# Order of the first loads, a first weight piece in halves, and a ring of eight slots

## The edit

- The ring has eight slots rather than six; the two new ones lie behind the other tiles, in space that a descriptor scratch of 8192 bytes leaves free.
- SyncE requests x, the first half of `q0`, its second half, `q1`, the transposed context, and then all other pieces of the ring, and only then the norm weights, indices and zero points. Before, the context was second, and two of the six pieces stood behind the indices and zero points.
- ScalarE calls its exponential once at the start, then splits x, the two halves of `q0`, `q1`, and only then the context. VectorE follows in that order.
- TensorE's first query products wait for the halves one by one, and one of the ten matmuls that run ahead of the transposes is gone.

```diff
--- before.py
+++ after.py
@@ -46,7 +46,8 @@
 
 KINDS = ("q0", "q1", "kv", "o0", "o1")
 PW = 1024
-RING = 6
+RING = 8
+DMA_SCRATCH = 8192
 
 
 def pieces_in_order():
@@ -82,7 +83,7 @@
 
 
 def build_program():
-    nc = bass.Bass("TRN2", target_bir_lowering=False)
+    nc = bass.Bass("TRN2", target_bir_lowering=False, dynamic_dma_scratch_size=DMA_SCRATCH)
 
     def inp(name, shape, dt=F32):
         return nc.dram_tensor(name, shape, dt, kind="ExternalInput").ap()
@@ -124,7 +125,7 @@
 
         wq = at(0, "wq", [P, 2, 2, KT, 512], F32R)
         wkv = at(32768, "wkv", [P, 2, KT, 2 * HD], F32R)
-        ring = at(49152, "ring", [P, RING, PW])
+        ring = [at(o, f"ring{n}", [P, PW]) for n, o in enumerate([49152 + 4 * PW * k for k in range(6)] + [211584, 215680])]
         qn = at(73728, "qn", [P, G * HD])
         kn = at(75776, "kn", [P, NB, HD])
         qT = at(76800, "qT", [P, NB, G, T])
@@ -196,9 +197,10 @@
         rstat = at(204544, "rstat", [P, 4])
 
 
-        s_const = sem("s_const")
+        s_const, s_table = sem("s_const"), sem("s_table")
         s_x, s_ctxT, s_norm, s_small_in = sem("s_x"), sem("s_ctxT"), sem("s_norm"), sem("s_small_in")
         s_raw = sems("s_raw", RING)
+        s_raw_first, s_hi_first, s_lo_first = sem("s_raw_first"), sem("s_hi_first"), sem("s_lo_first")
         s_bn, s_rstd, s_xn, s_byr = sem("s_bn"), sem("s_rstd"), sem("s_xn"), sem("s_byr")
         s_tx, s_xhi, s_xlo, s_chi, s_clo, s_nw = (sem(f"s_{n}") for n in ("tx", "xhi", "xlo", "chi", "clo", "nw"))
         s_hi, s_lo = ({k: sem(f"s_{part}_{k}") for k in ("q0", "q1", "kv")} for part in ("hi", "lo"))
@@ -246,7 +248,7 @@
             return w_in["kv"][u] if kind == "kv" else w_in[kind[0]][u, int(kind[1])]
 
         def piece_raw(kind, u):
-            return ring[:, PIECE_AT[kind, u] % RING, :]
+            return ring[PIECE_AT[kind, u] % RING][:, :]
 
         def piece_part(kind, u, part):
             if kind == "kv":
@@ -400,20 +402,22 @@
             sp.dma_start(piece_raw(kind, u), piece_dram(kind, u)).then_inc(s_raw[n % RING], 16)
 
         def sp_first(sp):
+            half = slice(0, PW // 2)
             sp.dma_start(xacc[:, :], x_in).then_inc(s_x, 16)
+            sp.dma_start(piece_raw("q0", 0)[:, half], piece_dram("q0", 0)[:, half]).then_inc(s_raw_first, 16)
+            half = slice(PW // 2, PW)
+            sp.dma_start(piece_raw("q0", 0)[:, half], piece_dram("q0", 0)[:, half]).then_inc(s_raw[0], 16)
+            sp_piece(sp, 1)
             sp.dma_start(xn[:, :].rearrange("p (k b t) -> p k b t", k=KT, b=NB), ctxT_in).then_inc(s_ctxT, 16)
-            for n in range(3):
+            for n in range(2, RING):
                 sp_piece(sp, n)
             sp.dma_start(normw[:, 0:2], norm_in).then_inc(s_norm, 16)
-            sp_piece(sp, 3)
             sp.wait_ge(s_const, 4)
             sp.dma_start(idx_raw[:, 0:8], gu_idx_in).then_inc(s_idx_in, 16)
             sp.dma_start(idx_raw[:, 8:16], dn_idx_in).then_inc(s_idx_in, 16)
             sp.dma_start(idx_raw[0:DOWN_ROWS[2], 16:20], dn_idx2_in).then_inc(s_idx_in, 16)
             sp.dma_start(z_raw[0:z_rows, :], z_in).then_inc(s_z_in, 16)
             sp.dma_start(z_scl[0:z_rows, :], zs_in).then_inc(s_z_in, 16)
-            for n in range(4, RING):
-                sp_piece(sp, n)
             sp.dma_start(packed[:, 0, :], gu_q_in[0]).then_inc(s_packed[0], 16)
 
         def sp_zero_points(sp):
@@ -473,7 +477,7 @@
 
         def pe_latents(pe):
             pe.wait_ge(s_const, 3)
-            pe_keep_clock(pe, b_tp, 10)
+            pe_keep_clock(pe, b_tp, 9)
             pe.wait_ge(s_xn, 1)
             for kt in range(KT):
                 mm = pe.transpose(b_tq[:, kt * P:(kt + 1) * P], qn[:, kt * P:(kt + 1) * P], ident[:, :])
@@ -491,7 +495,11 @@
             if j != 1:
                 need(pe, s_qn, j)
             for kt in range(KT):
-                if kt % 2 == 0:
+                if j == 0 and kt == 0:
+                    pe.wait_ge(s_lo_first, 1)
+                elif j == 0 and kt == 1:
+                    pe.wait_ge(s_lo["q0"], 1)
+                elif kt % 2 == 0:
                     pe.wait_ge(s_lo[f"q{kt // 2}"], j + 1)
                 for n, (l, r) in enumerate(PASSES):
                     mm = pe.matmul(query_bank(j)[:, :], kvT[:, l, kt, 1:3, :], wq[:, j % 2, r, kt, :],
@@ -837,12 +845,18 @@
 
         def act_first(act):
 
+            act.wait_ge(s_const, 1)
+            act.activation(rstat[:, 3:4], half_neg[:, 0:1], ACT.Exp).then_inc(s_table, 1)
+            act.wait_ge(s_tx, 1)
+            act.activation(kvT[:, HI, :, 1:3, :], b_tq[:, :].rearrange("p (k b t) -> p k b t", k=KT, b=NB), ACT.Copy).then_inc(s_xhi, 1)
+            w = PW // 2
+            act.wait_ge(s_raw_first, 16)
+            act.activation(piece_part("q0", 0, HI)[:, 0:w], piece_raw("q0", 0)[:, 0:w], ACT.Copy).then_inc(s_hi_first, 1)
+            piece_landed(act, "q0", 0)
+            act.activation(piece_part("q0", 0, HI)[:, w:PW], piece_raw("q0", 0)[:, w:PW], ACT.Copy).then_inc(s_hi["q0"], 1)
+            piece_hi(act, "q1", 0)
             act.wait_ge(s_ctxT, 16)
             act.activation(kvT[:, HI, :, 0::3, :], xn[:, :].rearrange("p (k b t) -> p k b t", k=KT, b=NB), ACT.Copy).then_inc(s_chi, 1)
-            piece_hi(act, "q0", 0)
-            act.wait_ge(s_tx, 1)
-            act.activation(kvT[:, HI, :, 1:3, :], b_tq[:, :].rearrange("p (k b t) -> p k b t", k=KT, b=NB), ACT.Copy).then_inc(s_xhi, 1)
-            piece_hi(act, "q1", 0)
             piece_hi(act, "kv", 0)
             piece_hi(act, "q0", 1)
 
@@ -1041,14 +1055,17 @@
             dve.wait_ge(s_x, 16)
             ln_stats(dve, 0, xacc)
             ln_apply(dve, 0, qn[:, :], xacc[:, :])
+            dve.wait_ge(s_xhi, 1)
+            dve.tensor_tensor(kvT[:, LO, :, 1:3, :], b_tq[:, :].rearrange("p (k b t) -> p k b t", k=KT, b=NB),
+                              kvT[:, HI, :, 1:3, :].bitcast(F32), ALU.subtract).then_inc(s_xlo, 1)
+            for half, ready, done in ((slice(0, PW // 2), s_hi_first, s_lo_first), (slice(PW // 2, PW), s_hi["q0"], s_lo["q0"])):
+                dve.wait_ge(ready, 1)
+                dve.tensor_tensor(piece_part("q0", 0, LO)[:, half], piece_raw("q0", 0)[:, half],
+                                  piece_part("q0", 0, HI)[:, half].bitcast(F32), ALU.subtract).then_inc(done, 1)
+            piece_lo(dve, "q1", 0)
             dve.wait_ge(s_chi, 1)
             dve.tensor_tensor(kvT[:, LO, :, 0::3, :], xn[:, :].rearrange("p (k b t) -> p k b t", k=KT, b=NB),
                               kvT[:, HI, :, 0::3, :].bitcast(F32), ALU.subtract).then_inc(s_clo, 1)
-            piece_lo(dve, "q0", 0)
-            dve.wait_ge(s_xhi, 1)
-            dve.tensor_tensor(kvT[:, LO, :, 1:3, :], b_tq[:, :].rearrange("p (k b t) -> p k b t", k=KT, b=NB),
-                              kvT[:, HI, :, 1:3, :].bitcast(F32), ALU.subtract).then_inc(s_xlo, 1)
-            piece_lo(dve, "q1", 0)
             piece_lo(dve, "kv", 0)
             piece_lo(dve, "q0", 1)
             dve_indices(dve)
```

## The computation

```
x = x + xattn(layernorm(x), ctx)
kv = concat([context, latents], axis=1)
q = latents @ Wq;  k = kv @ Wk;  v = kv @ Wv     # 32 query heads, 8 key/value heads of 128
q, k = rms_norm(q, q_norm_w), rms_norm(k, k_norm_w)
out = softmax(q k^T / sqrt(128)) v @ Wo
x = x + ffn_4bit(layernorm(x))                   # scales gathered by g_idx
x = x + channel_attention(ctx, layernorm(x), ctx)
x = x + lora_mixture_ffn(x)
```

## The kernel as it stood

| what | before |
|---|---|
| time, median of three runs | 199.35 us (199.29 to 209.1) |
| profiled execution | 197.78 us, span of its slowest core 196.2 us |
| TensorE busy | 173.2 us (88%) |
| VectorE, ScalarE, GpSimd busy | 131.0, 103.4, 83.4 us |
| 0 to 12.3 us | TensorE busy 6.11 us, clock 1.00, DMA share 0.72 |
| 12.3 to 20 us | TensorE busy 7.70 us, clock 0.78, DMA share 1.01 |
| 40 to 60 us | TensorE busy 19.75 us, DMA share 0.82 |
| 60 to 80 us | TensorE busy 18.57 us, DMA share 0.92 |
| 80 to 100 us | TensorE busy 19.82 us, DMA share 0.83 |

### Its profile

The page is one execution under the profiler, slowest core; times in us unless marked ns, Lnnn a source line. Parts: engine busy times, 40 slices in busy tenths (PEclk is TensorE's granted clock), DMA queues, the critical chain, the costliest instruction groups (busy, mean ns, idle before and its releaser), DMA issues.

```text
span 196.2 us, 3471 instructions; the slowest of 8 cores (193.5 to 196.2 us)
## 1 busy us (share of the span) xinstructions
PE 173.2 (88%) x951; PEld 134.2 (68%) x951; DVE 131.0 (67%) x201; ACT 103.4 (53%) x273; POOL 83.4 (42%) x102
## 2 busy tenths in 40 slices
PE   6649979899999799999999989988999993969993
PEld 6449768759678388694875438866988772756772
DVE  1386747589698795887937795999995366514231
ACT  0574856777958569786472451253458345520310
POOL 1102773753442703623288704860052469972000
PEclk9987999999999999999999999999999999699999
DMA  4899999666989889399899714830066000000001
GB/s 130 243 304 335 316 317 299 217 218 183 240 295 318 318 213 345 134 259 351 294 248 346 253 54 74 317 132 4 0 214 267 0 5 2 0 0 5 0 0 53
DMA packets 11349, 35.84 MB, mean 183 GB/s; under 512 B 2186, under 2 KB 3164, under 8 KB 10946
## 3 DMA queue, kind: packets, MB, share of 16 engines
q1 hardware_dynamic: 9218, 27.16, 42.6%
q0 software_dynamic: 2112, 8.46, 14.8%
HBM read 35.22 MB, written 0.39 MB: 181 GB/s over the span
## 4 chain that ended last, share of the span: by engine, by line
PE 42%; DMA 13%; DVE 12%; issue 12%; POOL 12%; ACT 6%; DVEq 1%; SPq 1%; POOLq 0%; ACTq 0%
DMA ring<-wo 9%; PE bank L497 8%; PE bank L561 7%; PE bank L510 5%; PE bank L664 4%; DMA ring<-wq 4%; POOL lora_w_lo L369 3%; POOL pr L1297 2%; PE bank L627 2%; DVE wkv L272 2%; PE bank L552 2%; PE bank L463 1%; DVE dn_raw L338 1%; POOL rms L1389 1%; PE bank L833 1%
## 5 line engine op out<-in xcount | busy, mean ns | idle before, releaser
L561 PE MATMUL bank<-ring,aoT 128*128 128x512 f32 x64 | 29.8, 598 | 3.0 <-DMA ring<-wo 1.6
L497 PE MATMUL bank<-wq,kvT 128*128 128x512 f32 x96 | 25.3, 415 | 3.6 <-DVE kvT L1049 3.6
L510 PE MATMUL bank<-wkv,kvT 128*128 128x256 f32 x192 | 25.6, 290 | 0.4 <-DVE wkv L272 0.4
L510 PEld LDWEIGHTS bank<-wkv,kvT 128*128 128x128 f32 x192 | 24.3, 193 | 1.0 <-issue 0.6
L497 PEld LDWEIGHTS bank<-wq,kvT 128*128 128x128 f32 x96 | 18.2, 197 | 8.0 <-issue 4.3
L272 DVE TENSOR_TENSOR wq<-ring,wq 128x1024 fp32r<-128x1024 f32 x16 | 19.5, 1218 | 4.0 <-ACT wq L268 3.8
L561 PEld LDWEIGHTS bank<-ring,aoT 128*128 128x128 f32 x64 | 11.2, 190 | 14.7 <-issue 14.6
L463 PE MATMUL bank<-ident 128*128 128x128 f32 x104 | 17.0, 312 | 2.9 <-POOL idx_raw L1366 2.0
L268 ACT ACTIVATE wq<-ring 128x1024 fp32r<-128x1024 f32 x16 | 16.9, 1066 | 3.8 <-DMA ring<-wq 3.8
L463 PEld LDWEIGHTS bank<-ident 128*128 128x128 f32 x104 | 14.8, 218 | 5.6 <-issue 5.6
L369 POOL TENSOR_TENSOR lora_w_lo<-lora_raw,lora_w_hi 128x512 fp32r<-128x512 f32 x12 | 16.1, 1359 | 2.3 <-ACT lora_w_hi L359 2.3
(11 more groups left out here) (170 smaller groups left out, 354.6 us busy)
## 6 DMA issues: line engine op xcount, KB each, us to landing
ring<-wq SPq DMA_DIRECT2D x16, 512.0 KB, 9.1
ring<-wo SPq DMA_DIRECT2D x16, 512.0 KB, 7.7
ring<-wkv SPq DMA_DIRECT2D x8, 512.0 KB, 8.2
lora_raw<-ldown SPq DMA_DIRECT2D x1, 1024.0 KB, 6.3
lora_raw<-worgT SPq DMA_DIRECT2D x1, 1024.0 KB, 6.8
lora_raw<-lup SPq DMA_DIRECT2D x1, 1024.0 KB, 8.8
packed<-gu_q SPq DMA_DIRECT2D x2, 344.0 KB, 9.6
xacc<-x SPq DMA_DIRECT2D x1, 256.0 KB, 3.2
```

Of the source, the lines that this page charges most:

```text
L497: mm = pe.matmul(query_bank(j)[:, :], kvT[:, l, kt, 1:3, :], wq[:, j % 2, r, kt, :], start=(kt == 0 and n == 0), stop=(kt == KT - 1 and n ...
L510: mm = pe.matmul(b_kv[:, b * 256:(b + 1) * 256], kvT[:, l, kt, 2 * b:2 * b + 2, :], wkv[:, r, kt, :], start=(kt == 0 and n == 0), stop=(kt ...
L561: mm = pe.matmul(b_res[:, :], aoT[j % 2][:, h, :, :], piece_raw(kind, j)[:, (h % 2) * D:(h % 2 + 1) * D], start=False, stop=(j == UNITS - ...
```

## On the chip

Change in run time: +1.9%.

The kernel became slower: the ratio of the changed kernel to the kernel before is 1.0194, 95% interval [1.0136, 1.0253], against a prediction of 196.4 / 199.35 = 0.985. The two executions of the changed kernel that count took 202.17 and 203.41 us, beside 199.11 to 199.35 us before (executions in which one die ran slower, at a lower granted clock, are left out of all times and ratios, and where the profile of one is read, it is read on the other die).

A forecast was written before the change was run, and what follows sets the result against it. TensorE was taken to bound the attention stage, busy for 173 of 196 us. An earlier start (1.5 us) plus fewer output-piece waits (1.4 us) gave 2.9 us: 199.35 becomes 196.4 us, range 194.0 to 199.0.

The forecast's parts named there:

- The first query product near 10.3 us: At the start: x copied first and a half weight piece sufficing start the query products about 2.0 us earlier than 12.29.
- the key/value products about 1.5 us earlier: At the start: key/value products began at 16.42, their weights were ready at 14.94, so the gain there is about 1.5 us.
- The eight slots save 1.4 of TensorE's 1.6 us of waits for output pieces: Attention stage: output pieces requested two pieces sooner; of TensorE's direct waits of 1.6 us, 1.4 us counted as gain.
- As many bytes stand ahead of that piece as before: Key/value weight piece at the start: its readiness, 14.94 us before, barely moves, limiting the gain there to about 1.5 us.
- should simply move forward, so little is given back: Stages after the attention: they follow it and move forward, with little of the 2.9 us given back.
- The strongest way to the other side is the halved scratch: GpSimd's gathers: scratch holding one only costs near 6.7 us, time 203.2 us or more; slower overall was given 0.06.

## Afterwards

### Why the prediction was wrong

The main cause of the 1.9% loss: the change moved the requests for the feed-forward's indices behind 4.5 MB of other loads, rather than 2.5 MB. They landed at about 20.8 us, VectorE stood 5.28 us waiting for them with unit 1's weights behind, and TensorE waited 4.62 us and then ran six products at the lower clock in 2.60 rather than 1.55 us. With the requests for indices, norm weights and zero points put back ahead of the last four weight pieces, and nothing else altered, the kernel took 0.9905 [0.9873, 0.9937] of the time before. With all requests left where the change put them and only the dependent work (VectorE's index and norm-weight arithmetic, GpSimd's first gather) moved later, it took 0.9923 [0.9893, 0.9954].

Step by step, as the prediction put it:

- The first query product near 10.3 us, and the key/value products about 1.5 us earlier, held back by their weights. Right. They began at 10.43 (12.29 before) and at 14.63 (16.42 before). The forecast did not price the clock, which helped: before, the twelve first products came after a wait of 3.55 us and took 4.34 us, with a granted clock of 0.50 from 14.0 to 16.6 us; in the changed kernel the two halves took 1.64 and 1.62 us at a clock of 1.00. In the kernel with the small requests put back, which has this earlier start and the eight slots, the time fell by 0.0095 of 199.3 us, 1.9 us, where 2.9 us had been forecast.
- The eight slots save 1.4 of TensorE's 1.6 us of waits for output pieces. Mis-sized. Eight slots alone, put into the kernel before, gave 0.9998 [0.9964, 1.0031], no gain give or take 0.7 us, while the waits were gone on every core. The 1.6 us was one core's; others waited 0 to 0.9 us. And on that core the wait for normalised queries grew from 1.8 to 2.8 us: a wait taken from one place in a chain uncovered the next one.
- "As many bytes stand ahead of that piece as before." True of the first key/value piece, and the only piece for which it was asked. For the requests that were moved back it was false: 2.0 MB more stood ahead of the indices.
- The later stages "should simply move forward, so little is given back". This is the step that failed. It put at nothing what the loads that were moved back would cost: the prediction looked for what each moved-up load frees, and never for what waits on the others. The runs showed 5.28 us of VectorE's waiting and 4.62 us of TensorE's, plus 1.05 us of lower clock, in its place. VectorE's index work stands in its list ahead of the low part (the remainder after rounding) of unit 1's second query piece, and in GpSimd's list the first gather stands ahead of the powers that normalise unit 1's queries. The reader can find both in the code, and the trace before showed the index work at 16.26 us, ahead of that low part at 18.91.
- "The strongest way to the other side is the halved scratch". Wrong rival. The scratch of 8192 bytes alone, in the kernel before, gave 1.0011 [0.9971, 1.0052], and GpSimd's two late gathers stayed 3.04 us apart (3.12 before).

Two orders made up the loss, that of the requests and that of an engine's list. The Trainium skill's page "DMA: Bandwidth & Descriptors", section "Queues, rings and completion order", says that the requests of SyncE share one row of rings and that each DMA engine consumes the descriptors of a ring in order. This trace agrees: 1.4 KB landed 11.76 us after its issue, when the 4.5 MB ahead of it could have gone through. The Trainium skill's page "TensorE: Matmul & The Clock Gate", section "Architectural detail: the array is 16× 32×32, not 1× 128×128", says that the queues of ScalarE and VectorE are strictly first in, first out. The trace agrees here too: VectorE idled 5.28 us while a weight piece whose high part was ready since 16.69 us stood behind the index work.

What stays open: how the 1.9 us of the best variant divides between the earlier start and the ring. Eight slots alone gave nothing, but with six slots and the earlier start three cores waited 0.8 to 1.9 us for output pieces, which no core did with eight, so the two may not be independent.

### What to carry to other kernels

When loads are reordered, list those that move back as well as those that move up: add the bytes now ahead of each in its queue, and look in every engine's list for what stands behind the first use of it. Here a load of a kilobyte at the end of a full queue came as late as the megabytes ahead of it, and two more ring slots made it later; send small loads with an early reader ahead of bulk prefetch, or move their readers back, in all the lists where they stand. And a sum of waits for one cause is not what removing it gives: 1.6 us of waits for output pieces gave nothing, as another wait stood behind them, and a stall of 4.62 us cost 5.7 with the lower clock that followed it. Check what would have ended the next wait.

### What the runs showed that was not expected

- Moving the first reader alone was not enough: VectorE's wait of 5.28 us went, and behind GpSimd's wait of 3.73 us at the gather TensorE stood 4.92 us for the normalised queries of unit 1 (201.75 us in one execution). In the changed kernel GpSimd had waited 3.35 us there too, hidden behind TensorE's own delay.
- A stall of 4.6 us was followed by a granted clock of 0.60 and then 0.50 over the next 3.8 us, which added over a fifth to the price of the stall (1.05 us on 4.62). The length of the stall alone did not decide it: in the changed kernel with six slots, six products took 2.90 us (clock 0.50) after a wait of 2.66 us on one core, and 1.61 us (clock 1.00) after a wait of 3.55 us on another.
- The descriptor scratch of 8192 bytes cost nothing that can be measured with these twenty gathers on a core (1.0011 [0.9971, 1.0052]).
